# Windowed attention and its feed-forward layer on one core: quarters of the feed-forward inside the attention tiles, 64x64 score pieces

### Which function is being tuned?

```python
def _layer(x, wqkv, qs, ksc, wo, lg, lb, w1, b1, w2, b2):
    h = shift_token(x)                       # half of the channels from the token before
    q, k, v = jnp.split(h @ wqkv, 3, axis=-1)    # then 8 heads of 64
    q = l2norm(q) * qs
    k = l2norm(k) * ksc
    q, k = rotary_xpos(q, k)
    o = local_attention(q, k, v)             # softmax over 128 keys, windows of 64
    x = x + o @ wo
    h = shift_token(x)
    mu = h.mean(-1, keepdims=True)
    var = h.var(-1, keepdims=True)
    h = (h - mu) / jnp.sqrt(var + 1e-05) * lg + lb
    h = h @ w1 + b1
    a, g = jnp.split(h, 2, axis=-1)
    x = x + (a * jax.nn.gelu(g, approximate=False)) @ w2 + b2
```

### What was edited?

The two layers become one loop of 32 slots, one for each tile. In slot st the engines project queries and keys of tile st + 2, compute scores, maxima, exponentials, transposed probabilities and weighted values of tile st, and values and transposed queries and keys of tile st + 1. The feed-forward of a block is cut into four quarters, done in four of the slots that follow the block's attention; only the last block's feed-forward is left for the stretch behind the loop, beside the tokens' preparation. Scores are computed as 64x64 pieces, four for a pair of heads, straight from a ring of transposed queries and keys (`qkT`) with no block-diagonal copy. The subtraction of the maxima moves from DVE into the bias of eight exponentials of 128 columns each on ACT. The second copy of the values is made by two DMAs per tile; the squares and the rotation read other sources, and the clamp of the norms moves from DVE to GpSimd (POOL).

```diff
...
+RING = WIN + SEQ
+TILES_AT = ((0, 0), (1, 1), (0, 1), (1, 0))
+NTILES = LAYERS * TILES
+AHEAD = 2
+FFNS = LAYERS * BATCH
...
+            for g in range(NTILES):
+
+                sp.wait_ge(s("zeroed"), 4)
+                sp.wait_ge(s("v_copied"), g + 1)
+                if g >= 3:
+                    sp.wait_ge(s("o_ps"), g - 2)
+                if g >= 2:
+                    sp.wait_ge(s(f"v_moved{g % 2}"), 32 * (g // 2))
+                sp.dma_start(vw0[0:WIN, g % 4, :, :], vw1[0:WIN, g % 4, :, :]).then_inc(s(f"v_moved{g % 2}"), 16)
+                sp.dma_start(vw0[WIN:P, (g + 1) % 4, :, :], vw1[WIN:P, g % 4, :, :]).then_inc(s(f"v_moved{g % 2}"), 16)
+
...
+            def ring_copy(c):
+
+                at = WIN + (c % TPB) * P
+                act.wait_ge(s("qkT_ps"), c + 1)
+                if c >= 2:
+                    act.wait_ge(s("scored"), c - 1)
+                act.activation(qkT[:, :, :, at:at + P], pB[:, :, :].rearrange("p n (r k) -> p n r k", r=PAIRS),
+                               ACT.Copy).then_inc(s("qkT_copied"), 1)
+
+            def exponentials(c):
+                act.wait_ge(s("max_done"), c + 1)
+                if c >= 2:
+                    act.wait_ge(s("pT_ps"), c - 1)
+                for u in range(HEADS):
+                    act.activation(prob[:, c % 2, u * P:(u + 1) * P], pC[:, u // PAIRS, (u % PAIRS) * P:(u % PAIRS + 1) * P],
+                                   ACT.Exp, bias=mx[:, c % 2, u:u + 1]).then_inc(s("exped"), 1)
+
+            def prob_copy(c):
+                act.wait_ge(s("pT_ps"), c + 1)
+                if c >= 1:
+                    act.wait_ge(s("o_ps"), c)
+                act.activation(pT, pB[:, :, :].rearrange("p a n -> p (a n)"), ACT.Copy).then_inc(s("pT_copied"), 1)
...
+            for st in range(-AHEAD, NTILES + 1):
+                f, q = (st - 4) // 4, (st - 4) % 4
+                if st == 0:
+
+                    act.wait_ge(s("lru_min"), 1)
+                    act.activation(lru_r, lru_u, ACT.Sqrt, scale=-1.0, bias=1.0).then_inc(s("lru_sqrt"), 1)
+                if st == 1:
+                    act.wait_ge(s("lru_scan"), BATCH)
+                if st + AHEAD < NTILES:
+                    raw_copy(st + AHEAD)
+                if st >= 1:
+                    out_copy(st - 1)
+                if st + AHEAD < NTILES:
+                    squares(st + AHEAD)
+                if 0 <= st < NTILES:
+                    exponentials(st)
+                if 0 <= f < FFNS - 1 and q == 1:
+                    square_centred(f)
+                if 0 <= st + 1 < NTILES:
+                    value_copy(st + 1)
+                if 0 <= f < FFNS - 1:
+                    if q == 1:
+                        centred_copy(f)
+                    if q == 2:
+                        gelu(f, 0)
+                if 0 <= st < NTILES:
+                    prob_copy(st)
+                if 0 <= f < FFNS - 1 and q == 2:
+                    gelu(f, 1)
+                if 0 <= st + 1 < NTILES:
+                    ring_copy(st + 1)
+                if 0 <= f < FFNS - 1 and q == 2:
+                    gelu(f, 2)
+
+            act.wait_ge(s("wT_ps"), 1)
+            act.activation(wguT[:, 0:512], pC[:, 0, :], ACT.Copy)
+            act.activation(wguT[:, 512:2 * I1], pC[:, 1, 0:2 * I1 - 512], ACT.Copy)
...
-                        dve.tensor_reduce(mx[:, c % 2, :], pC[:, :, :].rearrange("p v (r k) -> p (v r) k", r=PAIRS),
-                                          AX.X, ALU.max).then_inc(s("max_done"), 1)
-                    if 1 <= st <= NT:
-                        dve.wait_ge(s("max_done"), c + 1)
-                        if c >= 2:
-                            dve.wait_ge(s("pT_ps"), c - 1)
-                        dve.tensor_tensor(prob[:, c % 2, :].rearrange("p (u k) -> p u k", k=P),
-                                          pC[:, :, :].rearrange("p v (r k) -> p (v r) k", r=PAIRS),
-                                          mx[:, c % 2, :].unsqueeze(2).broadcast_to([P, 8, P]),
-                                          ALU.subtract).then_inc(s("subbed"), 1)
...
+            def maxima(c):
+                dve.wait_ge(s("scored"), c + 1)
+                if c >= 2:
+                    dve.wait_ge(s("exped"), HEADS * (c - 1))
+                dve.tensor_reduce(mx[:, c % 2, :], pC[:, :, :].rearrange("p a (r k) -> p (a r) k", r=PAIRS),
+                                  AX.X, ALU.max, negate=True).then_inc(s("max_done"), 1)
...
+            for st in range(-AHEAD, NTILES):
+                f, q = (st - 4) // 4, (st - 4) % 4
+                f = f if 0 <= f < FFNS - 1 else None
+                if st + AHEAD < NTILES:
+                    rotate_half(st + AHEAD)
+                if st >= 0:
+                    maxima(st)
+                if f is not None and q == 2:
+                    scaled(f)
+                if st + AHEAD < NTILES:
+                    square_sums(st + AHEAD)
+                    rope_sum(st + AHEAD)
+                if f is not None and q == 2:
+                    hidden_product(f, 0)
+                if 0 <= st + 1 < NTILES:
+                    unit_norms(st + 1)
...
+            def queries_keys(c):
+
+                l, b, i = c // TILES, c // TPB % BATCH, c % TPB
+                hT = xs[:, b, i * P:(i + 1) * P]
+                if l == 0:
+                    pe.wait_ge(s("xs_done"), 2 * (b + 1))
+                else:
+                    pe.wait_ge(s("ffn_added"), 2 * (b + 1))
+                if c >= 1:
+                    pe.wait_ge(s("raw_done"), 2 * c)
+                f, q = (c - AHEAD - 5) // 4, (c - AHEAD - 5) % 4
+                if 0 <= f < FFNS - 1:
+                    if q == 0:
+                        pe.wait_ge(s("attn_added"), 2 * (f + 1))
+                    if q == 1:
+                        pe.wait_ge(s("cen_copied"), f + 1)
+                        pe.wait_ge(s("var_done"), f + 1)
+                    if q == 2:
+                        pe.wait_ge(s("hid_done"), 3 * f + 3)
+                pe.matmul(pA[:, 0, :], hT, wqkv_sb[:, l, 0:512], start=True, stop=True).then_inc(s("qk_ps"), 1)
+                pe.matmul(pA[:, 1, :], hT, wqkv_sb[:, l, 512:1024], start=True, stop=True).then_inc(s("qk_ps"), 1)
...
+            def scores(c):
+
+                if c >= 1:
+                    pe.wait_ge(s("exped"), HEADS * c)
+                f, q = (c - 7) // 4, (c - 7) % 4
+                if 0 <= f < FFNS - 1:
+                    if q == 0:
+                        pe.wait_ge(s("hid_done"), 3 * f + 2)
+                    if q == 1:
+                        pe.wait_ge(s("ffn_added"), 2 * (f + 1))
+                own = WIN + (c % TPB) * P
+                for a, w in TILES_AT:
+                    m = 1 if w else (2 if c % TPB == 0 else 0)
+                    h = slice(64 * a, 64 * a + 64)
+                    pe.matmul(pC[64 * w:64 * w + 64, a, :].rearrange("p (r k) -> p r k", r=PAIRS), identb[h, h],
+                              mask0_sb[h, m, :].unsqueeze(1).broadcast_to([64, PAIRS, P]), start=True, stop=False)
+                pe.wait_ge(s("qkT_copied"), c + 1)
+                for r in range(PAIRS):
+                    for a, w in TILES_AT:
+                        h = slice(64 * a, 64 * a + 64)
+                        dst = pC[64 * w:64 * w + 64, a, r * P:(r + 1) * P]
+                        keys = qkT[h, 1, r, own:own + P]
+                        if not w:
+                            dst = dst.rearrange("p (x k) -> p x k", x=2)
+                            keys = qkT[h, 1, r, own - WIN:own + WIN].rearrange("p (x k) -> p x k", x=2)[:, ::-1, :]
+                        mm = pe.matmul(dst, qkT[h, 0, r, own + w * WIN:own + (w + 1) * WIN], keys,
+                                       start=False, stop=(r == PAIRS - 1))
+                mm.then_inc(s("scored"), 1)
+
+            def probs_transposed(c):
+
+                pe.wait_ge(s("exped"), HEADS * (c + 1))
+                for u in range(8):
+                    mm = pe.transpose(pB[:, u // 4, (u % 4) * P:(u % 4 + 1) * P], prob[:, c % 2, u * P:(u + 1) * P], identf[:, :])
+                mm.then_inc(s("pT_ps"), 1)
...
+            def weighted_values(c):
+
+                pe.wait_ge(s("pT_copied"), c + 1)
+                pe.wait_ge(s("v_copied"), min(c + 2, NTILES))
+                if c >= 1:
+                    pe.wait_ge(s("oT_copied"), c)
+                if c % TILES == 4:
+                    pe.wait_ge(s("b1_done"), c // TILES + 1)
+                for g in range(max(c - 1, 0), c + 1):
+                    pe.wait_ge(s(f"v_moved{g % 2}"), 32 * (g // 2 + 1))
+                for u in range(HEADS):
+                    a, r = divmod(u, PAIRS)
+                    for w in range(WINS):
+                        vals = vw1 if w else vw0
+                        mm = pe.matmul(pE[64 * w:64 * w + 64, a, r * (DH + 1):(r + 1) * (DH + 1)],
+                                       pT[:, u * P + 64 * w:u * P + 64 * w + 64],
```

(215 more changed lines are left out.)

722 lines of the change are left out of this document (236 added, 486 removed).

### What does the profiler show before the change?

How to read it: one execution, slowest core, us unless ns; L and a number is a source line. 1 busy time by engine, 2 the same in 40 slices (tenths; PEclk the granted TensorE clock), 3 DMA queues, 4 the chain that set the end, 5 groups by cost and what they waited for, 6 DMA issues and landing times.

```text
span 789.4 us, 12656 instructions
## 1 busy us (share of the span) xinstructions
PE 657.5 (83%) x4825; PEld 413.6 (52%) x4825; DVE 561.3 (71%) x984; ACT 444.2 (56%) x717; POOL 283.6 (36%) x161
## 2 busy tenths in 40 slices
PE   3559999997898689999987898456887798989896
PEld 2136676675444356766665454223565555556443
DVE  5798999995255579999973378547899576667201
ACT  3829999994211479999983134132222465556664
POOL 4445665660030456666640644310554100000000
PEclk9869999999899989999999899757898999999899
DMA  6400000000000000000000002053000000000000
GB/s 208 107 1 1 1 1 2 1 2 1 0 1 0 1 0 2 1 2 2 1 2 1 0 1 61 18 142 100 1 1 0 4 2 3 2 5 1 30 15 14
DMA packets 17191, 14.57 MB, mean 18 GB/s; under 512 B 6082, under 2 KB 15212, under 8 KB 17132
## 3 DMA queue, kind: packets, MB, share of 16 engines
q1 hardware_dynamic: 17132, 13.76, 6.1%
HBM read 6.22 MB, written 1.05 MB: 9 GB/s over the span
## 4 chain that ended last, share of the span: by engine, by line
PE 38%; DVE 11%; issue 5%; ACT 2%; SPq 2%; DMA 1%; POOL 1%; DVEq 0%; ACTq 0%; POOLq 0%
PE pE L1470 5%; DVE nm L976 4%; PE pA L1354 3%; PE pC L1263 3%; PE pB L1361 3%; SPq L324 2%; PE pB L1219 2%; PE pE L1302 2%; PE pC L1184 1%; PE pE L1188 1%; PE pB L1273 1%; PE pA L1287 1%; PE pE L1244 1%; PE pA L1288 1%; PE pA L1356 1%
## 5 line engine op out<-in xcount | busy, mean ns | idle before, releaser
L976 DVE TENSOR_REDUCE nm<-pA 128x1 f32<-128x512 f32 (+3 forms) x224 | 109.5, 530 | 40.3 <-PE pA L1356 39.9
L373 POOL TENSOR_TENSOR arena<-arena 128x512 f32<-128x512 f32 x64 | 85.4, 1357 | 117.5 <-ACT arena L560 64.0
L382 POOL TENSOR_TENSOR rn<-ss,mhalf 128x16 f32<-128x16 f32 x32 | 104.8, 3275 | 14.5 <-DVE ss L843 11.5
L644 ACT ACTIVATE arena<-pB 128x512 f32<-128x512 f32 x136 | 78.3, 602 | 45.3 <-PE pB L1363 42.2
L1354 PE MATMUL pA<-arena 128*128 128x512 bf16 (+3 forms) x256 | 68.5, 310 | 20.4 <-DVE nm L976 12.9
L1263 PEld LDWEIGHTS pC<-arena 128*128 128x128 f32 x512 | 61.5, 196 | 17.4 <-ACT arena L520 17.1
L1263 PE MATMUL pC<-arena 128*128 128x128 f32 x512 | 66.6, 284 | 2.7 <-ACT arena L520 2.6
L1361 PE MATMUL pB<-arena 128*128 128x512 bf16 (+3 forms) x217 | 56.1, 303 | 3.3 <-ACT arena L644 3.3
L1219 PE MATMUL pB<-identf,arena 128*128 128x128 f32 x256 | 37.6, 293 | 23.6 <-DVE arena L879 22.8
L516 ACT ACTIVATE arena<-pB 64x512 f32<-64x512 f32 x64 | 37.9, 592 | 31.0 <-PE pB L1219 30.4
L497 ACT ACTIVATE arena<-pC,b1e_sb 128x512 f32<-128x512 f32 (+1 forms) x24 | 16.4, 684 | 60.5 <-PE pC L1184 60.5
(11 more groups left out here) (225 smaller groups left out, 1532.0 us busy)
## 6 DMA issues: line engine op xcount, KB each, us to landing
arena<-arena SPq DMA_DIRECT2D x24, 128.0 KB
arena<-arena SPq DMA_DIRECT2D x48, 64.0 KB
arena<-wqkv SPq DMA_DIRECT2D x2, 768.0 KB, 5.0
x_tok<-x SPq DMA_DIRECT2D x4, 256.0 KB, 4.1
out<-lru_out SPq DMA_DIRECT2D x4, 256.0 KB, 2.3
arena<-w SPq DMA_DIRECT2D x2, 341.0 KB
rope_sb<-rope SPq DMA_DIRECT2D x1, 512.0 KB, 4.0
arena<-wo SPq DMA_DIRECT2D x2, 256.0 KB
```

What stands on the lines that cost most here:

```text
L373: pool.tensor_tensor(ropeA[:, v].rearrange("p (h d) -> p h d", h=HEADS), raw[:, g % 2, v].rearrange("p (h d) -> p h d", h=HEADS), table[:, ...
L382: pool.tensor_tensor(rn[:, g % 2, :], ss[:, g % 2, :], mhalf[:, :], ALU.pow).then_inc(s("rn_done"), 1)
L644: act.activation(dst, src, ACT.Exp).then_inc(s("e_done"), 1)
L976: dve.tensor_reduce(nm[:, b % 2, qt, 2 * r + heads.start:2 * r + heads.stop], src, AX.X, ALU.max, negate=True).then_inc(s("m_done"), 1)
```

### What were the times without the change?

| | |
|---|---|
| median of 3 runs | 794.51 us |
| profiled execution | 791.27 us, span 789.4 us, mean granted clock 0.937 |
| first to last score product of the two layers | 44.8 us to 414.0 us |
| first score product of the later main loop | 536.8 us |
| PE busy | 657.5 us (83%) |
| DVE busy | 561.3 us (71%) |
| ACT busy | 444.2 us (56%) |
| POOL busy | 283.6 us (36%) |

### Did it help?

Run time went up by 5.7%.

The changed kernel takes 838.35 us (median of 4 runs, 837.69 to 840.13) against 793.4 us for the kernel before in the same comparison: a ratio of 1.057, interval 1.0536 to 1.0603. It is slower by 45 us. The profiled execution has a span of 837.0 us.

The account below looks back on a forecast made before the run. It took a serial chain per slot, plus unhidden feed-forward, as the bound: 32 slots at 13.8 us (442), 15 start and about 80 behind give 537 us against 492, 45 more, less 8. Predicted 830 us, range 790 to 870; slower 0.81.

Parts of the forecast that it names:

- The chain: Attention slot in the loop: one tile's steps from scores to weighted values run serially, with 3.55 us behind, 12.3 us per slot.
- from scores to transposes: First part of the slot: scores 1.3 us, maxima 1.25, eight exponentials 2.2 plus 0.1 to start.
- from there to the weighted values: Middle of the slot: transposes and their copy, to the first weighted value, 2.7 us.
- from the weighted values to the next scores: End of the slot: weighted values 1.15 us, then key and output transposes, query and key products and masks, 3.55.
- The 64x64 pieces run side by side: Score products: four pieces side by side, about 1.3 us; if not, each slot 2.1 us longer and about 895 us.
- The feed-forward: Feed-forward pieces in the loop: partly hidden in the 3.6 us exponential wait; 6.3 us per block remain, 1.6 per slot.
- the slot with the output product: Feed-forward piece in the loop: the output product adds 0.8 us per block.
- the slot with Gelu: Feed-forward piece in the loop: copy delayed 1.4 us, third hidden product 1.7, its Gelu and product 1.9.
- Gelu's table: Feed-forward in the loop: Gelu's table load of 1.28 us and its own time delay the copy by 1.4 us.
- The loop and what follows: Loop of 32 slots at 13.8 us, 442 us, less 8 us for slots without feed-forward; then about 80 us behind.
- The start: Before the loop: 15 us of start added to the stretch's sum.
- The stretch behind the loop: From the loop to the later main loop: about 80 us, where the last tokens took 70 before.

### Why was the prediction right?

The forecast was slower, 830 us, for one reason: each tile's scores, maxima, exponentials, transposes, copy and weighted values were put into one slot, one behind the other. The measured time is 838 us against 793 us before, and that reason is the main cause. With the probabilities handled one slot later and the multiplication by the norms moved ahead in VectorE's queue, the same operations take 784.6 us in place of 838.4 us, 1.3% less than the kernel before (0.987 of it, 0.9821 to 0.9919). Everything else of the change is still in that kernel: the quarters of the feed-forward in the loop, the 64x64 pieces, the eight exponentials and the copies by DMA. So none of these by itself explains the loss. With one exponential of 1.02 us per tile in place of eight of 2.17 us together the changed kernel takes 805.1 us, though ScalarE is busy for only half of the span.

Point by point:

- *The chain, forecast at 12.3 us per slot.* It is 11.31 us. The slot with the output projection has this length in the changed kernel in five of seven blocks, and so has nearly every slot when the feed-forward is left out of the loop and the waits are filled with idle products (763.3 us). There, from scores to transposes it was 4.60 us (forecast 4.85), from there to the weighted values 2.21 (2.7), and from the weighted values to the next scores 4.50 (4.7). The kernel before needed 8.75 us per tile, with PE full.
- *The 64x64 pieces run side by side, forecast at 1.3 us.* They do: 16 products took 1.04 us, where 8 full ones took 2.05 us before. That is 1 us less per tile; one after another, at the 0.256 us per product of before, they would take an estimated 4.1 us. The Trainium skill, "TensorEngine Tiling (Array Packing)", section "Available Configurations", lists 64x64 as a setting with four tiles in the array; the 1.04 us agree with it.
- *The feed-forward, forecast at 6.3 us per block beyond the chain.* It was 10.0 us beyond four slots of 11.31, the mean of the six blocks whose four slots all lie before the last score product (54.7 to 56.4 us each). One part of the excess is a term that I left out, the clock. In one slot with the centring, weighted values, key transposes and query products took 1.93, 1.76 and 2.9 us in place of 1.08, 0.93 and 1.7, 2.8 us in all; in the slot with the output product before it, transposes and that product took 1.76 and 3.44 us in place of 0.93 and 2.68. Counted so over all slots of the trace it is an estimated 3.0 us per block. The rest, 7.0 us for what I had summed to 6.3, is near by two errors of opposite sign: the slot with Gelu was 4.1 us beyond the chain (forecast 5.0), the slot with the output product 2.5 us beyond it where the clock was full (forecast 0.8).
- *Gelu's table.* I charged 1.4 us per block for the load and Gelu's own time ahead of the copy, and none for the load back, which delays the exponentials of the next slot, the one with the output product, by 1.1 us. With the exponential in place of Gelu the 16 loads vanish and the kernel takes 828.6 us, 9.7 us less for 20.5 us of loads. The Trainium skill, "ScalarE: Activation LUTs", section "What ACT_TABLE_LOAD costs", gives about 1283 ns for one; the profile has the same 1283 ns.
- *The loop and what follows.* 32 slots at 13.8 us, less 8 us, were to take 434 us; the loop took 426.5 us. That this is so near is luck in part: the chain was forecast 0.94 us per slot too long, 29 us over the loop, and this hid the lower clock, which the forecast did not have and which cost an estimated 31 us of the loop (10 of them in its first four slots, which hold no feed-forward). The start was forecast 15 us later and was 6.7 us later. The stretch behind the loop was forecast at 80 us, for which the prediction shows no row but says that the last tokens took 70 before, and was 106 us. It is the largest miss of the sum, and the start and the loop, both shorter than forecast, hid 16 of its 26 us. PE is busy for 58.6 of the 106 us, at 0.73 of its clock; its longest waits are 15.0 us for VectorE's last step of the quantization and 10.5 us for its normalised tokens. No run separated the causes.

How much of the loss is the chain, and how much the clock? Of the 157 us that the loop costs beyond the two attention stretches, the bare chain is 81 us (31 times 11.31 us, less 269.2), the clock an estimated 31 us, and the remaining 45 us are feed-forward work that the waits did not hide. But the clock's part comes from the chain too. With the feed-forward left out of the loop the kernel took 838.4 us (a single run), as long as with it, because PE then sat idle for 2.5 and 1.1 us in a slot and was granted half of the clock (0.52 of 2.4 GHz) for about 6.6 us behind the first of these waits, which made slots of 13.65 us. That the two times are the same is chance: the unhidden work is gone, and the lower clock takes 2.3 us in every slot. Three useless products per slot, put into these waits, brought the granted clock in the loop from 0.75 to 1.00 and the time from 838.4 to 763.3 us. So the waits of this chain cost twice: once as waits, and once more in the work behind them, which ran at half speed. The change saved 117 us outside the loop and lost 157 us in it; with the chain cut the loop lasts 371 us at 0.99 of the clock, not 426.5 at 0.91.

The Trainium skill, "TensorE: Matmul & The Clock Gate", section "HAM oscillation — how this bites in real kernels", describes a kernel whose repeated waits for DMA throw the array back to the half rate in every turn; the 0.52 granted here behind a wait for ScalarE is the same pattern.

Cutting only the part that shows in the list of waits was not enough. With the probabilities one slot later, but VectorE's queue as it was, the kernel took 846.4 us: 49.7 us of waits for the multiplication by the norms had replaced 40.8 us of waits for the exponentials. The norms were ready (in one slot 9 us earlier); the multiplication stood in the queue behind the work of a tile whose query product had only just been made. The move of that multiplication alone, without the later probabilities, was not run; in the changed kernel PE never waits for it.

### What carries over to other kernels?

When work of another stage is to fill the waits of a software pipeline, first lay the chain of one tile along one slot and add it up from the rows before; if it is longer than the busiest engine's work, the slot is at least the chain, whatever fills it, and its steps are better spread over two slots. Look at the granted clock by slot as well: here the waits that returned in every slot cost again in the products behind them, and the slots whose waits were filled kept the full clock. After moving one step, look at each engine's queue for steps whose operands are long ready but which stand behind fresh work: there the next chain forms.

### What did the runs show of the hardware that was not expected?

- Adding three products of 128x512 per slot, which nothing reads, made the kernel without feed-forward in its loop 75 us faster (838.4 to 763.3 us), the granted clock of the loop going from 0.75 to 1.00.
- Without these products, from the second slot on, no wait of PE was longer than about 2.5 us (2.52 and 1.11 us in a slot of 13.66 us), and in every slot the transposes and weighted values behind the waits ran at half speed (3.08 us from transposes to weighted values where the filled loop has 2.21).
- The clamp of 16 norms took 1.10 us on POOL in the mean, where VectorE had taken 0.38 us; PE never waited for what comes of it in the changed kernel.
